# Blocks 4 and 5 by chunks of two sequences, three scans on GpSimd, and earlier maxima in the last attention

## What was changed

The next norm, the scan, the transposes and the routing of blocks 4 and 5 are taken chunk by chunk. VectorE solves chunk 0, GpSimd chunks 1 to 3, in plain multiplies and adds; from chunk 2 on forces, and from chunk 1 on turned solutions, norms and gates, stand between the units of block 5. The reciprocal root of these norms is a power on GpSimd, the sigmoid of the gates a tanh (both before: a table function of ScalarE and more on VectorE). The offsets' matmuls go to block 3, their sums to GpSimd. The slab of ones for block 6 is written in 8 parts beside the last chunk of block 5. In block 6 the first scores run 16 pairs of heads ahead in place of 14, the maxima are turned at unit 5 of 16 in place of 7, the results go back 3 units later, and TensorE gets matmuls without use once the first scores have run out. Loops of block 5 are written out.

```diff
-AHEAD = PAIRS + 6
+AHEAD = 2 * PAIRS
+TURN, BACK = 5, 15
...
+        def pool_rstd(gp, n, c):
+            i = slice(TPC * c, TPC * (c + 1))
+            gp.wait_ge(S("var"), norm_no(n, c=c))
+            gp.tensor_tensor(lnt[:, 5, i], lnt[:, 6, i], minus_half[:], ALU.pow).then_inc(S("sd"), 1)
         def pool_block4(gp):
+            own, both, quarter = buf_b[:, 0:E * D], buf_b[:, E * D:2 * E * D], E * D // 4
+            gp.wait_ge(S("off_in"), 1)
+            ch.link(gp.tensor_tensor(both, own, b2_all[:].rearrange("p e d -> p (e d)"), ALU.add))
...
             gp.memset(wave_b[:, :, 0:P], 0.0).then_inc(S("pads4"), 1)
+            gp.wait_ge(S("pads4"), 2)
+            def solve(c, norms):
+                src, dst, q = wave_a, wave_b, slice(2 * c, 2 * c + 2)
+                gp.wait_ge(S("force4"), c + 1)
+                for k in range(7):
+                    s_ = 1 << k
+                    for n, cc in norms.get(k, ()):
+                        pool_rstd(gp, n, cc)
+                    ch.link(gp.tensor_scalar(dst[:, q, P:], src[:, q, P - s_:3 * P - s_], wave[:, 1, k:k + 1], None, ALU.mult))
+                    ch.link(gp.tensor_tensor(dst[:, q, P:], dst[:, q, P:], src[:, q, P:], ALU.add))
+                    lo = P if s_ < P // 2 else 2 * P
+                    ch.link(gp.tensor_tensor(dst[:, q, lo:], dst[:, q, lo:], src[:, q, lo - 2 * s_:3 * P - 2 * s_], ALU.add))
+                    src, dst = dst, src
...
+            pool_rstd(gp, 4, 0)
+            pool_rstd(gp, 4, 1)
+            solve(1, {2: [(4, 2)], 3: [(5, 0)], 4: [(4, 3)]})
+            solve(2, {3: [(5, 1)]})
+            solve(3, {3: [(5, 2)]})
+            pool_rstd(gp, 5, 3)
         def pool_block6(gp):
-            gp.memset(k_slab.rearrange("p u h t -> p (u h t)"), 1.0).then_inc(S("slab_ones"), 1)
+            for i in range(8):
+                gp.wait_ge(S("acc5"), (NCH - 1) * (E + 1) + i)
+                gp.memset(slab[:, 2 * CH * i:2 * CH * (i + 1)], 1.0).then_inc(S("slab_ones"), 1)
...
# TensorE, block 5
+            def beside(c, m):
+                if c == 0 and m < KF:
+                    if m % 2 == 0:
+                        pe_xt(pe, 4, 2 + m // 2)
+                    else:
+                        pe_force(pe, 2 + m // 2)
+                if c + 1 < NCH and m == 6:
+                    pe_turn(pe, c + 1)
+                if c + 1 < NCH and m == 10:
+                    pe_xt(pe, 5, c + 1)
...
+            up(0)
+            for n in range(NCH * UNITS):
+                if n + 1 < NCH * UNITS:
+                    up(n + 1)
+                beside(n // UNITS, n % UNITS)
+                down(n)
# TensorE, block 6
-                if n % HEADS == HEADS - 9 and n // HEADS + 1 < NB:
+                if n % HEADS == TURN and n // HEADS + 1 < NB:
                     top_turn(n // HEADS + 1)
-                if n >= 12 and (n - 12) % 8 == 0:
-                    back((n - 12) // 8)
+                if n >= BACK and (n - BACK) % 8 == 0:
+                    back((n - BACK) // 8)
+                if n == 2 * (NB * PAIRS - AHEAD) + 4:
+                    pe.wait_ge(S("max6"), NB * PAIRS)
+                if n >= 2 * (NB * PAIRS - AHEAD) + 4:
+                    keep_busy(pe, n % 4, 1)
...
# VectorE, block 4 (solve: the scan of before, for one sequence at a time, on the two of chunk 0)
+            back(0)
+            dve_var(v, ch, 4, stats, c=0)
+            back(1)
+            dve_norm(v, ch, 4, x_rows, "xn", c=0)
+            dve_var(v, ch, 4, stats, c=1)
+            dve_norm(v, ch, 4, x_rows, "xn", c=1)
+            solve()
+            back(2)
+            dve_var(v, ch, 4, stats, c=2)
+            dve_out4(v, ch, 0)
+            dve_norm(v, ch, 4, x_rows, "xn", c=2)
+            dve_var(v, ch, 5, stats2, c=0)
+            back(3)
+            dve_norm(v, ch, 5, x_rows, "xn", c=0)
+            dve_var(v, ch, 4, stats, c=3)
+            dve_norm(v, ch, 4, x_rows, "xn", c=3)
...
# VectorE, block 5 (first, second: the choice of two experts for the four tiles of chunk c)
+            for n in range(NCH * UNITS):
+                c, m = n // UNITS, n % UNITS
+                product(n)
+                if n > 0 and (n - 1) % UNITS >= KF - 1:
+                    add(n - 1)
+                if m == 0:
+                    first, second = dve_gates(v, ch, c)
+                    first()
+                if m == 1:
+                    second()
+                if c + 1 < NCH:
+                    if m == 7:
+                        dve_out4(v, ch, c + 1)
+                    if m == 8:
+                        dve_var(v, ch, 5, stats2, c=c + 1)
+                    if m == 9:
+                        dve_norm(v, ch, 5, x_rows, "xn", c=c + 1)
```

More of the change, by code:

```diff
@@ L298, in link, with xn_no, xt_no @@
                 self.wait()
-        BY_CHUNK = (2,)
+        BY_CHUNK = (2, 4, 5)
+        NORMS = ((4, 0), (4, 1), (4, 2), (5, 0), (4, 3), (5, 1), (5, 2), (5, 3))
+        TURNS = ((4, 0), (4, 1), (5, 0), (4, 2), (4, 3), (5, 1), (5, 2), (5, 3))
         def norm_no(n, tag="x", c=0):
+            if n in (4, 5):
+                n, c = 4, NORMS.index((n, c))
             return 1 + c + (n > 0 or tag == "r") + sum(NCH if m in BY_CHUNK else 1 for m in range(n))
+        def xn_no(n, c):
+            return 4 * NTILE + TPC * (NORMS.index((n, c)) + 1) if n in (4, 5) else NTILE * n + TPC * (c + 1)
+        def xt_no(n, c):
+            return 4 * NCH + TURNS.index((n, c)) + 1 if n in (4, 5) else NCH * n + c + 1
         moe_cfg = {
@@ L550, in _ @@
             gp.memset(tiny[:], TINY).then_inc(S("consts"), 1)
+            gp.memset(minus_half[:], -0.5).then_inc(S("consts"), 1)
             gp.iota(desc[:], [[-1, E]], base=E, channel_multiplier=0, allow_small_or_imprecise_dtypes=True)\
@@ L566, in _, with xt_bank @@
             pool_moe(gp, 7)
+        def xt_bank(n, c):
+            return 2 if n == 5 else 6 if n == 4 and c >= 2 else c % 2
         def act_norm(act, n, tag="x", c=None):
@@ L632, in act_moe @@
                 act_omega(act)
+            if n == 3:
+                act.wait_ge(S("idle_ps"), 1)
+                for half in range(2):
+                    last = act.activation(buf_b[:, chunk_cols(half)], bank(5 + half), ACT.Copy)
+                last.then_inc(S("off_in"), 1)
             def rows(j, u):
@@ L664, in act_moe @@
                 for c in range(NCH):
-                    if c >= 2 and n + 1 in BY_CHUNK:
+                    if c >= 2 and n + 1 == 2:
                         act_norm(act, n + 1, c=c - 2)
@@ L714, in act_omega, with act_force @@
             act.activation(om[:, 3:4], om[:, 2:3], ACT.Ln, bias=1.0).then_inc(S("ln4"), 1)
+        def act_force(act, c):
+            act.wait_ge(S("force_ps4"), c + 1)
+            act.activation(wave_a[:, 2 * c:2 * c + 2, P:], bank(7 if c >= 2 else 2 + c).rearrange("p (b t) -> p b t", t=L),
+                           ACT.Copy, scale=float(np.float32(DT) ** 2)).then_inc(S("force4"), 1)
         def act_block4(act):
[L717 to L734, removed]
+            act_xt(act, 4, 0)
+            act_xt(act, 4, 1)
+            act.wait_ge(S("pads4"), 2)
+            act_force(act, 0)
+            act_force(act, 1)
+            act_xt(act, 5, 0)
         def act_proj6(act):
@@ L741, in act_block5, with gates @@
         def act_block5(act):
[L742 to L759, removed]
+            def gates(c):
+                act.wait_ge(S("logit5"), c + 1)
+                act.activation(em(0)[:, :, TPC * c:TPC * (c + 1)],
+                               bank(2, 0, TPC * E).rearrange("p (i e) -> p e i", e=E), ACT.Tanh, scale=0.5)\
+                    .then_inc(S("scores5"), 1)
+            for n in range(NCH * UNITS):
+                c, m, u = n // UNITS, n % UNITS, n % 2
+                if n >= 2:
+                    act.wait_ge(S("h5"), n - 1)
+                act.wait_ge(S("up5"), n + 1)
+                act.activation(hid[:, u, :], bank(u), ACT.Silu).then_inc(S("silu5"), 1)
+                if m == 0:
+                    gates(c)
+                if n in (1, 3):
+                    act_xt(act, 4, 2 + n // 2)
+                if n in (2, 4):
+                    act_force(act, 1 + n // 2)
+                if m == UNITS - 1 and c + 1 < NCH:
+                    act_xt(act, 5, c + 1)
         def act_block6(act):
@@ L816, in _ @@
             act_block4(act)
-            act_offsets(act)
             act_block5(act)
@@ L830, in pe_xt @@
         def pe_xt(pe, n, c):
-            pe.wait_ge(S("xn"), NTILE * n + TPC * (c + 1))
-            if c >= 2:
+            pe.wait_ge(S("xn"), xn_no(n, c))
+            if c >= 2 and n not in (4, 5):
                 pe.wait_ge(S("xt"), NCH * n + c - 1)
             for j in range(TPC):
-                last = pe.transpose(bank(c % 2, j * P, (j + 1) * P), xn[:, TPC * c + j, :], ident[:])
+                last = pe.transpose(bank(xt_bank(n, c), j * P, (j + 1) * P), xn[:, TPC * c + j, :], ident[:])
             last.then_inc(S("xt_ps"), 1)
```

(168 more changed lines are left out.)

127 lines of the change are left out of this document (54 added, 73 removed).

## What the kernel has to compute

```python
# block 4: a linear recurrence in time for every channel, from Bx
def step(carry, Bx_t):
    u_next = u_prev + dt * (-omega * v_prev + Bx_t)
    v_next = v_prev + dt * u_next
# block 5: one shared expert (4 slices of 128 columns), and 8 routed experts with gates
shared = silu(xf @ shared_w1.T) * (xf @ shared_w2.T) @ shared_w3.T
scores = sigmoid(xf @ router_w.T)
_, top_idx = top_k(scores + expert_bias, 2)
gates = scores * one_hot(top_idx, 8).sum(-2)
h1, h2 = split(einsum('td,ehd->teh', xf, w12), 2, -1)
routed = einsum('teh,edh->td', silu(h1) * h2 * gates[:, :, None], w3)
# block 6: attention with 16 heads of 8 channels, rotary positions, softmax over all 256 keys
attn = softmax(einsum('bhqd,bhkd->bhqk', q, k) * scale)
# block 7: out = sum over e of  relu((x * mask_e) @ W1[e] + b1[e]) @ W2[e] + b2[e]
```

## Baseline

| | us |
|---|---|
| median of 3 executions (855.09 to 863.92) | 855.96 |
| profiled execution, its own time | 863.45 |
| profiled execution, span of the trace | 861.7 |
| busy in the span: PE / DVE / ACT / POOL | 637.8 / 497.6 / 293.9 / 204.3 |
| mean granted TensorE clock | 0.824 |
| scan of block 4, L1607 (DVE, 1024 columns), 14 instructions | 17.4, mean 1.279 |
| scan of block 4, L1611 (DVE, 1024 and 512 columns), 14 instructions | 15.4, mean 1.142 |
| unit of block 5 on VectorE: product L1655, 48 instructions | 33.0, mean 0.687 |
| sum of two SBUF operands, L1724 (DVE, 512 columns), at 580.57 with GpSimd idle | 0.69 |
| memset of the slab, L503 (POOL), from 416.08 | 6.92 |
| maxima of block 6, L1736 (DVE), 64 instructions | 76.3, mean 1.221 |

### Profiler output for the unedited kernel

How to read it: one execution, slowest core, us unless ns; L and a number is a source line. 1 busy time by engine, 2 the same in 40 slices (tenths; PEclk the granted TensorE clock), 3 DMA queues, 4 the chain that set the end, 5 groups by cost and what they waited for, 6 DMA issues and landing times. The chain is left out here.

```text
span 861.7 us, 12601 instructions
## 1 busy us (share of the span) xinstructions
PE 637.8 (74%) x3829; PEld 416.3 (48%) x3830; DVE 497.6 (58%) x1164; ACT 293.9 (34%) x586; POOL 204.3 (24%) x253
## 2 busy tenths in 40 slices
PE   3661799981755499383399999977899898853993
PEld 1461576750644276263365666643244332452762
DVE  5758343336995643479836446579787751254442
ACT  3321233325621133351032222225177756321331
POOL 1000577760000377300300000006111000003772
PEclk9865799995895599787589999979699957665997
DMA  6960111129301112200100000008924200010124
GB/s 189 353 224 0 37 53 52 49 46 281 137 1 49 22 50 52 68 1 0 47 0 1 2 0 0 0 0 189 252 40 76 40 2 2 1 49 22 48 50 121
DMA packets 58398, 56.12 MB, mean 65 GB/s; under 512 B 8881, under 2 KB 48337, under 8 KB 57969
## 3 DMA queue, kind: packets, MB, share of 16 engines
q1 hardware_dynamic: 52880, 44.41, 18.4%
q0 software_dynamic: 5472, 11.15, 5.0%
HBM read 39.03 MB, written 16.32 MB: 64 GB/s over the span
## 5 line engine op out<-in xcount | busy, mean ns | idle before, releaser
L466 POOL DMA_INDIRECT xs<-x_rows_dram,row_in x85 | 81.7, 962 | 278.6 <-DVE row_in L1401 247.4
L475 POOL DMA_INDIRECT y_rows<-ys,row_out x85 | 84.0, 989 | 41.2 <-issue 20.7
L835 PE MATMUL psum<-ident,xn 128*128 128x128 f32 x128 | 31.1, 397 | 84.4 <-DVE xn L1272 84.4
L1736 DVE TENSOR_REDUCE tops<-psum 128x4 f32<-128x1024 f32 x64 | 76.3, 1221 | 29.4 <-PE psum L1138 29.4
L783 ACT ACTIVATE w<-psum 128x512 f32<-128x512 f32 x128 | 72.8, 597 | 39.7 <-PE psum L1159 37.9
L1479 DVE TENSOR_TENSOR hid<-psum,b_all 128x512 f32<-128x512 f32 x62 | 42.9, 692 | 60.1 <-PE psum L930 54.3
L638 ACT ACTIVATE xst<-psum 128x128 f32<-128x128 f32 x85 | 23.6, 277 | 148.1 <-PE psum L920 148.1
L930 PE MATMUL psum<-w_a,xst 128*128 x124 | 68.5, 639 | 4.7 <-issue 3.5
L835 PEld LDWEIGHTS psum<-ident,xn 128*128 128x128 f32 x128 | 23.1, 213 | 91.4 <-DVE xn L1272 70.7
L946 PE MATMUL psum<-w_a,hidt 128*128 x496 | 65.8, 276 | 0.0
L1655 DVE TENSOR_TENSOR hidt<-hid,psum 128x512 f32<-128x512 f32 x48 | 33.0, 687 | 55.3 <-ACT hid L755 55.3
(11 more groups left out here) (279 smaller groups left out, 1155.8 us busy)
## 6 DMA issues: line engine op xcount, KB each, us to landing
w_a<-in_L_ffn_W SPq DMA_DIRECT2D x2, 2048.0 KB, 9.7
b_all<-in_L_ffn_b SPq DMA_DIRECT2D x2, 2048.0 KB, 19.4
x_rows_dram<-xn SPq DMA_DIRECT2D x12, 256.0 KB, 2.4
buf_a<-y_rows SPq DMA_DIRECT2D x12, 256.0 KB, 4.0
w_b<-q_dram SPq DMA_DIRECT2D x16, 192.0 KB, 4.2
w_b<-k_dram SPq DMA_DIRECT2D x16, 192.0 KB, 5.3
w_b<-in_L_ffn_W SPq DMA_DIRECT2D x1, 2048.0 KB, 15.0
q_dram<-buf_a SPq DMA_DIRECT2D x4, 384.0 KB, 6.5
```

Source lines behind the costliest of these rows:

```text
L466: gp.indirect_dma_start(out=xs[:, j % 4, :], out_offset=None, in_=x_rows_dram[:, :], in_offset=bass.IndirectOffsetOnAxis(ap=row_in[:, j:j ...
L475: gp.indirect_dma_start(out=y_rows[:, :], out_offset=bass.IndirectOffsetOnAxis(ap=row_out[:, j:j + 1], axis=0), in_=ys[:, j % 4, :], in_of ...
L835: last = pe.transpose(bank(c % 2, j * P, (j + 1) * P), xn[:, TPC * c + j, :], ident[:])
L1736: v.tensor_reduce(tops[:, s % 2, :].rearrange("p (z t) -> p z t", z=2)[:, :, 2 * h:2 * h + 2], psum[:, b:b + 2, :].rearrange("p z (t k) -> ...
```

## Expected

VectorE's serial scan, offsets, norm and routing took 77 us before block 5's experts, then TensorE set the pace. 856 - 21 (blocks 4 and 5) - 11 (attention) + 1 (offsets) = 825 us, range 804 to 843.

## On the chip

The edit saved 3.3% of the run time.

The changed kernel took 830.34 us (median of 4 executions, 826.71 to 830.97), the kernel before 856.65 us beside it; the ratio is 0.9668, with a 95% interval of 0.9606 to 0.973. That is 26.3 us less.

The account below looks back on a forecast made before the run.

Parts of the forecast that it names:

- The start of the experts, near 400: Block 5: experts start once two sequences are through, near 392, or near 400 with GpSimd beside VectorE; 36 us less.
- The scan of a quarter: VectorE's scan ahead of block 5's experts: a quarter estimated at 10 us, about 1.2 us per instruction of 1024 columns.
- 15 us more in the units: Block 5's units: moved transposes, forces and logits add about 10 us on TensorE; VectorE's moved work adds 5 us of waits.
- GpSimd in time: Scans beside block 5's experts: GpSimd needs some 22 us a chunk, 1.16 us per 512 columns, within a chunk's 33 us.
- 11 us less in the attention: Block 6: maxima turned two units earlier and filler matmuls at the end remove half clock and waits, about 11 us less.
- 1 us more in block 3 for the offsets: Block 3: the offsets moved there may cost 1 us.
- slower by a half clock in block 5: Block 5: GpSimd holds up VectorE, TensorE waits every unit, half clock half the time; some 885 us; slower by over 1% 0.05.

## Afterwards

### Why the prediction was right in its sum, and where its terms were wrong

The main cause of the measured gain is the earlier start of the experts of block 5. In the trace of the kernel before their first matmul stands at 435.97 us, in that of the changed kernel at 401.49, because only two of the eight sequences have to be scanned, turned (transposed back), normed and routed before TensorE has work that lasts 143 us. Most of it is VectorE's scan, which ran from 375.18 to 409.10 us in the kernel before:

```profile
375.18 1.28 DVE L1607 SCALAR_TENSOR_TENSOR w_b<-w_b,wave 128x1024 f32<-128x1024 f32 x1 [3.98 <-ACT w_b L724]
...
409.10 0.28 DVE L1632 COPY off_sum<-psum 128x128 f32<-128x128 f32 x1
```

It takes 15.2 us in the changed kernel, 18.7 less. The stretch behind the scan takes 13.9 us in place of 26.9 (some 6 of these 13 us are a memset, see below), and the stretch ahead of it 2.6 us less. The kernel pays this back in part: the 48 units of the experts take 142.9 us in place of 132.2. What is left, 34.5 less 10.7, is 23.8 of the 26.3 us. The changed kernel with the attention of before shows that nothing of the new attention is needed for it: it took 821.1 us, a ratio of 0.9655 (0.9547 to 0.9762) to the kernel before on its chip, and its fastest execution, 817.6 us, lies 23.3 us below the fastest of the kernel before there, 840.9.

**The start of the experts, near 400: right, by both its parts.** The scan of a quarter was put at 10 us; with GpSimd's doubling steps (its scans of the other chunks) left out it took 10.5 us, and with them 15.2. GpSimd beside VectorE was put at 8 us; leaving its steps out brought the start from 401.5 to 393.7. Of the 34.5 us some 6 are the memset on GpSimd behind which a norm had stood for 5.66 us: moved later in the kernel before, it alone brought the start from 436.0 to 429.0, and 1.0 of these 7.0 us came from ahead of it.

**15 us more in the units: the waits were mis-sized.** The forecast was 10 us of work moved to TensorE and 5 us of waits, on top of units that it took to last 136 us (that window reaches past them; they lasted 132.2). The moved work is on TensorE as foreseen. Four windows over 401.5 to 544 of the changed kernel give it (busy us and instructions of PE and PEld; granted clock, DMA share, GB/s): logits, transposes of the normed rows, forces, and turned solutions.

```profile
401.50:544.00 142.50, 4.30 (x32) 4.83 (x32) 0.98 0.00 1
401.50:544.00 142.50, 3.00 (x20) 2.50 (x20) 0.98 0.00 1
401.50:544.00 142.50, 2.04 (x4) 0.76 (x4) 0.98 0.00 1
401.50:544.00 142.50, 1.80 (x12) 1.50 (x12) 0.98 0.00 1
```

They sum to 11.1 us, some of it overlapped: over the units TensorE was busy for 138.4 us in place of 128.7 and idle for 4.5 in place of 3.5, 10.7 us more together. So the waits for VectorE came to 1 us and not 5: what VectorE does beside the units lay almost wholly in TensorE's shadow. Where TensorE did wait, GpSimd had a part in it: without its doubling steps the units were 2.1 us shorter. A second trace of the changed kernel has units of 144.8 us, so all this holds to some 2 us.

**GpSimd in time: right, though its price was too low.** A chunk's scan was put at 22 us, to fit within the 33 us of a chunk's experts, and took 35 (418.07 to 452.98, of which 3.5 are a wait for VectorE and a reciprocal root). The sum was short too: its 20 instructions of 512 columns make 23 us at the foreseen 1.16 us, and they took 1.57 and 1.27. The last solution was done at 488.3 and turned at 497.05, so it was still 8.7 us early.

**11 us less in the attention: the step that failed.** The clock was taken to fall to half in the attention of the kernel before, and that was read from one trace, whose execution took 863.45 us where the median was 855.96. How long it falls differs from execution to execution. In the trace of the kernel before the attention's exponentials took 116.9 us from first to last, with the memset later 121.5, and with the old attention in the changed kernel 100.9, at 1.00 to the end. The new attention does hold the clock, as forecast: 106.9 to 107.0 us in all four traces that have it whole. But it has a cost that the prediction put at nothing. From the last sum of block 5 to the last norm of block 7 it took 182.3 us; the old attention took 173.1 where it kept its clock, 195.3 in the trace of the kernel before, and 201.8 with the memset later. So by these traces its worth lies between 9 us lost and 13 to 20 us won, by what the clock does in the old one. Of the 9 us, 6.1 are the matmuls without use at the end: without them the exponentials took 100.8 us, and the clock still stood at 1.00. Another 2.9 lie ahead of the first exponential (54.9 against 52.0 us), where two more pairs of scores are computed; but the old attention took 53.5 and 55.2 us there in the kernel before, so that this is a cost of the change is not shown. With the attention changed alone no difference could be measured, 849.97 us and a ratio of 1.0037 (0.9999 to 1.0074); the fastest execution of the kernel before on that chip, 840.9 us, lies 9 us below this. What the new attention did bring to the kernel before is even times: nine of its ten executions lay between 848.3 and 851.9 us, those of the kernel before between 840.9 and 907.0. Of the measured 26.3 us the earlier start leaves it 2.5, no more than the scatter of the stages.

**1 us more in block 3 for the offsets: right.** From the transposes of block 3 to the return of its first rows it took 95.8 us before (262.98 to 358.77) and 96.9 after (261.68 to 358.59). Not foreseen was that the sums of the offsets on GpSimd hold up VectorE's first sum behind block 3 (2.32 us in place of 0.69); the same move takes 1.7 us of such sums off VectorE's path, from 409.10 in the kernel before.

**Not slower by a half clock in block 5.** The forecast gave 0.05 to a slower end, at some 885 us, with GpSimd holding up every unit and TensorE at half clock. The clock was 0.70 over the first 7.5 us of the units and 1.00 from 409 on.

The sum came out right, 825 us forecast and 830.3 measured, because two errors met: some 4 us too little gain for blocks 3 to 5, and some 8 too much for the attention. That it lies this close is in part luck; the start of the experts, which carries the gain, is not.

What stays open: why the old attention's maxima came in time, and the clock stayed up, behind the changed blocks and not in the traces of the kernel before; the two attentions differ there in nothing but what ran ahead of them. The margin is tenths of a microsecond: where TensorE did not wait for a sequence's rows it used them 6.4 us after the first of their DMAs (641.87 to 648.25, the old attention in the changed kernel), and in the kernel before they once came 6.8 us after it (681.29 to 688.08). Also, the changed kernel and the runs that take one part out of it ran on different chips (it is not on record which one the first run of the changed kernel had), so their difference in time is read from the lengths of their stages.

### What to carry to other kernels

Where one stage runs at one engine's pace and the stage before it leaves that engine idle, hand over the first quarter as soon as it is ready and fit the rest in between: it costs the busy engine only the moved work itself (11 us here for 34 won, 6 of these by a memset taken out of the way). Work on GpSimd is not free beside VectorE: ask of every VectorE instruction on the path whether it reads two operands from SBUF, or multiplies by a scalar from SBUF to SBUF, for these stood to the end of a GpSimd instruction. A clock lost in one trace is no loss to be counted in full: look how far that execution lies from the median, and price the matmuls that are to hold the clock (6 us here) before they are put in. Here the new blocks with the old attention took 821.1 us, and with the new one 828 to 830 on other chips.

### What the runs showed of the hardware

VectorE stands behind GpSimd for whole instructions, and only some of its instructions do. A sum of 4 columns with both operands in SBUF took 1.23 us beside a GpSimd sum of 1.27 us, and 0.15 us where GpSimd was idle; a norm's multiply by a scalar stood 5.66 us in the memset of the kernel before. The products of block 5, with one operand in PSUM, took 0.687 us before and 0.685 us after, with GpSimd busy beside them for 31 of 36 us (434 to 470). The Trainium skill, "SBUF — State Buffer", section "SBUF: two separate sides", says that VectorE and GpSimd share a pair of ports under an exclusive lock held for the whole instruction, wanted by VectorE instructions in a two-port mode or with two SBUF inputs, the latter only against a GpSimd instruction that reads SBUF. The traces agree: in the memset, which reads nothing, VectorE's sums of two SBUF operands went on in 0.18 us, and only the multiply by a scalar stood, with what was queued behind it.

The clock could stay low through work without a gap. With the memset moved later in the kernel before, behind a wait of 1.42 us it stood at 0.50, which is the lower of the two levels, 1.2 GHz, from 618 to 650, with TensorE busy for 31.68 of these 32 us; in the kernel before itself it stood at 0.51 from 688 to 709, after a wait of 1.16 us. Elsewhere in these two traces waits of 0.7 to 1.2 us left it at 1.00, and so did one of 1.56 us at 623, so the length of the wait before it does not say whether the clock falls.

A power of 4 columns on GpSimd, for the reciprocal root, took 1.0 to 1.4 us, and VectorE waited 1.13 us for one of them, at 367.63, ahead of the first expert.
